# Attention inside a transformer layer: the product with V taken for two key chunks at a time, with the softmax sums right behind it

**Profile.** How to read it: one execution, slowest core, us unless ns; L and a number is a source line. 1 busy time by engine, 2 the same in 40 slices (tenths; PEclk the granted TensorE clock), 3 DMA queues, 4 the chain that set the end, 5 groups by cost and what they waited for, 6 DMA issues and landing times.

```text
span 1204.6 us, 16588 instructions
## 1 busy us (share of the span) xinstructions
PE 1136.9 (94%) x5810; PEld 750.0 (62%) x5810; DVE 729.6 (61%) x1194; ACT 550.8 (46%) x960; POOL 496.1 (41%) x296
## 2 busy tenths in 40 slices
PE   7998799999999999999999878889999999999996
PEld 4785454545455454545544236677789999998874
DVE  1332585777767677776778358744356666664153
ACT  2211035565555556555565633343245666664125
POOL 0311237477674857758487873107300000002500
PEclk7999789999999999999999998989999999999997
DMA  4654324140332314132237333307247776775603
GB/s 152 232 202 129 89 54 106 36 106 10 75 93 62 80 36 117 33 77 56 62 80 192 125 100 107 100 18 226 51 105 208 211 213 207 224 202 122 100 1 140
DMA packets 151684, 136.57 MB, mean 113 GB/s; under 512 B 43121, under 2 KB 119153, under 8 KB 151360
## 3 DMA queue, kind: packets, MB, share of 16 engines
q1 hardware_dynamic: 143040, 113.45, 34.3%
q0 software_dynamic: 8576, 22.23, 6.5%
HBM read 79.72 MB, written 31.47 MB: 92 GB/s over the span
## 4 chain that ended last, share of the span: by engine, by line
PE 86%; DVE 5%; ACT 4%; issue 2%; SPq 1%; DMA 1%; POOL 0%; ACTq 0%; POOLq 0%; DVEq 0%
PE bank L690 26%; PE bank L780 11%; PE bank L928 11%; PE bank L814 11%; PE bank L827 10%; PE bank L768 8%; PE bank L835 4%; ACT prob L1130 2%; PE bank L697 2%; PE bank L724 1%; PE bank L721 1%; DVE mx L1355 1%; SPq L393 1%; ACT rows L1271 1%; DVE rows L1485 1%
## 5 line engine op out<-in xcount | busy, mean ns | idle before, releaser
L1355 DVE TENSOR_REDUCE mx<-bank 128x1 f32<-128x512 f32 x512 | 327.1, 681 | 143.4 <-PE bank L780 143.0
L1130 ACT ACTIVATE prob<-bank 128x512 f32<-128x512 f32 x512 | 286.4, 596 | 239.6 <-PE bank L814 235.3
L619 POOL TENSOR_TENSOR psum<-psum,prob 128x1024 f32<-128x1024 f32 x128 | 300.3, 2380 | 0.0
L780 PE MATMUL bank<-Ks,Qs 96*128 96x512 f32 x512 | 214.0, 441 | 14.0 <-DMA Qs<-plane_qhi 8.0
L814 PE MATMUL bank<-Qs,Ks 97*128 97x512 f32 x512 | 212.0, 421 | 11.4 <-ACT prob L1130 10.6
L780 PEld LDWEIGHTS bank<-Ks,Qs 96*128 96x128 f32 x512 | 99.0, 194 | 131.4 <-DVE mx L1355 65.5
L619 POOL TENSOR_TENSOR psum<-prob,prob 128x1024 f32<-128x1024 f32 x32 | 75.6, 2382 | 201.8 <-PE bank L835 160.7
L814 PEld LDWEIGHTS bank<-Qs,Ks 97*128 97x128 f32 x512 | 96.1, 190 | 78.4 <-ACT prob L1130 52.5
L827 PE MATMUL bank<-prob,V 128*32 128x512 f32 x1024 | 136.4, 605 | 0.9 <-ACT prob L1130 0.9
L669 POOL DMA_DIRECT2D oe_d<-oe_sb x16 | 8.7, 546 | 237.6 <-ACT oe_sb L1251 236.5
L768 PE MATMUL bank<-xThi,Wsl 128*128 128x512 f32 x256 | 103.7, 419 | 0.0
(11 more groups left out here) (213 smaller groups left out, 2132.4 us busy)
## 6 DMA issues: line engine op xcount, KB each, us to landing
raw<-in_L_ffn_W_dram SPq DMA_DIRECT2D x120, 256.0 KB, 3.4
Ks<-plane_khi SPq DMA_DIRECT2D x64, 128.0 KB, 2.3
Qs<-plane_qhi SPq DMA_DIRECT2D x64, 128.0 KB, 2.3
raw<-in_L_ffn_sw_dram SPq DMA_DIRECT2D x30, 256.0 KB, 3.6
xin<-in_L_attn_x_dram SPq DMA_DIRECT2D x16, 256.0 KB, 4.3
v_d<-v_sb POOLq DMA_DIRECT2D x16, 256.0 KB, 2.3
Wsl<-wt_d SPq DMA_DIRECT2D x16, 256.0 KB, 4.3
Ks<-plane_klo SPq DMA_DIRECT2D x32, 128.0 KB, 2.3
```

The lines of the kernel that those rows point to most:

```text
L619: po.tensor_tensor(psum[:, pr], (prob[0] if kc == 1 else psum)[:, pr], prob[kc % RING][:, pr], ALU.add).then_inc(sem("sum_done"), 1)
L780: mm = nc.tensor.matmul(dst, Qs[b][0:96, hh, q0:q0 + P], Ks[b][0:96, hh, part * 512:part * 512 + 512], start=True, stop=True)
L1130: ACTV(prob[kc % RING][:, hh, :], score_bank[i % SCORE], ACT.Exp, scale=SCALE).then_inc(sem("exp_done"), 1)
L1355: ins = RED(mx[(hf + ahead) % 2][:, 4 * hh + qt, part:part + 1], src, AX.X, ALU.max)
```

**Timings so far.**

| what | value |
|---|---|
| median of 3 runs | 1210.16 us (1209.59 to 1210.74) |
| the profiled execution's own time, and its span | 1206.2 us, 1204.6 us |
| TensorE (PE) busy | 1136.9 us, 94% of the span |
| VectorE (DVE) / ScalarE (ACT) / GpSimd (POOL) busy | 729.6 / 550.8 / 496.1 us |
| chain that ended last | PE 86%, DVE 5%, ACT 4%, POOL 0% |
| its part at the score, smax and V lines (L814, L780, L827) | 11%, 11%, 10% |
| its part at the sums (L835) and the projections (L768) | 4%, 8% |
| row maxima on VectorE (L1355) | 512 of 681 ns |
| exponentials on ScalarE (L1130) | 512 of 596 ns |

**Task.**

```python
# x: (2, 1024, 512) f32; 16 heads of 32; projections q, k, v, o with bias and a rank-16 update
scores = jnp.einsum('bhqd,bhkd->bhqk', q, k) * SCALE
attn = jax.nn.softmax(scores, axis=-1)
out = jnp.einsum('bhqk,bhkd->bhqd', attn, v)
...
x = _layernorm(x + attention(x))
x = _layernorm(x + moe(x))      # top-1 of 8 experts with capacity, and a shared expert
```

**Modification.** The product with V is no longer issued in every eighth. In eighths 0, 2, 4 and 6, after the second score tile, the products of the two chunks before are issued back to back. The late sums follow directly behind the pair in eighth 0, and the early sums directly behind the pair in eighth 2 (they were behind the fourth score tile of eighths 0 and 1). The other engines' programs are as they were.

```diff
-SUMS_AT = 1
+SUMS_AT = 2
...
             for kc in range(KC):
                 for i in range(HG):
                     score(v, HG * kc + i)
-                    if i == 1 and (kc or not v.first):
+                    if i == 1 and kc % 2 == 0 and (kc or not v.first):
+                        values(v, kc - 2)
                         values(v, kc - 1)
-                    if i == 3 and kc == 0 and not v.first:
-                        late_sums(v)
-                    if i == 3 and kc == SUMS_AT and not v.first:
+                        if kc == 0:
+                            late_sums(v)
+                    if i == 1 and kc == SUMS_AT and not v.first:
                         early_sums(v)
...
         def end(v):
+            values(v, -2)
             values(v, -1)
             late_sums(v)
             early_sums(v)
```

**Outcome.** The edit hardly moved the run time (+0.31%).

The change is a small loss. Median 1212.99 us (1203.40 to 1218.85, 34 runs) against 1209.82 us (1203.09 to 1215.73, 34 runs) for the kernel before, timed in turn on the same chips: ratio 1.0031, 95% interval 1.0018 to 1.0044. (A ratio here is taken over all runs of both kernels, so it can differ a little from that of the two medians.) The profiled execution took 1214.02 us, its span 1212.4 us. 1186 us, in a range of 1177 to 1202, had been forecast.

A forecast was written before the change was run, and what follows sets the result against it. TensorE was taken to bound attention. 94 joins at 0.33 us were to save 31 us, less 7 us for waits, 24 us faster: 1186 us predicted, range 1177 to 1202.

The forecast's parts named there:

- 7 us off for every wait: Attention: 7 us deducted from the gain because ScalarE, VectorE and GpSimd, starved or started later, would make TensorE wait.
- A join saves 0.33 us: TensorE in attention: an isolated block costs 1.19 us, a joined one 0.86 us, so each join saves 0.33 us.
- 94 joins, all on TensorE's path: Attention: six joins a half over 15 halves plus four at the ends save 31 us, all on TensorE's path.
- An estimate of 6.3 us for a light pair of eighths: Late in light halves: eight exponentials of 4.4 us, a pair's 1.9 us and the restart, less overlap; 6.7 us before.
- GpSimd's later start, mostly hidden by the next half's first block: GpSimd's ten adds of 2.38 us start some 1.5 us later; the next half's 3.7 us block mostly hides this.
- VectorE's row maxima, taken into the 7 us for the middle halves: Eighths 2 and 3: nine row maxima of 0.68 us and a reciprocal may hold TensorE 0.5 to 1 us, half the halves.

**Why the forecast was wrong.**

**The cause.** The change joins V products of two key chunks and the softmax sums into long blocks on TensorE. It costs 0.3% (1213.0 against 1209.8 us, ratio 1.0031) because it gains 7.5 us in the first 13 halves of attention and loses 11.7 us in the last three: with the new order in the first 13 halves alone the kernel took 1202.0 us, with it in the last three alone 1221.2 us, beside 1209.5 us for the kernel before. The joins gained so little because, outside the stretches filled with projections, the old short blocks had stood in times in which TensorE would have waited for ScalarE or VectorE anyway, and the long blocks starve those two. In the last three halves the joined V products cost 6.5 us when done alone (1214.7 against 1208.2 us) and the moved sums 4.1 us (1212.3 against 1208.2 us).

**The sum.** The forecast took 94 joins at 0.33 us, 31 us, all as TensorE's own time, and 7 us off for every wait that they would bring: 24 us faster. Measured, the kernel is 3.2 us slower, so by its own sum the waits, the clock and the joins that saved nothing cost some 34 us in place of 7.

**A join saves 0.33 us: right, where TensorE is full.** An isolated block costs 1.19 us and a joined one 0.86. In pairs of eighths filled with projections the time went from 9.29 to 8.93 us, as counted.

**94 joins, all on TensorE's path: wrong, and the largest error.** In eighths without projections TensorE is held by a round trip (the way of a score tile to ScalarE and of its bank back): a score may start only when the exponential two tiles back has freed one of two PSUM banks. The last half, which has nothing else between the scores, shows it barest. Timeline of PE (start us, us, operation, in brackets the idle time before it and its releaser) in the kernel before, one chunk at a time:

```profile
686.12 0.99 PE L814 MATMUL bank<-Qs,Ks 97*128 97x512 f32 x2 [0.45 <-ACT prob L1130]
687.04 1.07 PE L827 MATMUL bank<-prob,V 128*32 128x512 f32 x8
688.04 0.73 PE L814 MATMUL bank<-Qs,Ks 97*128 97x512 f32 x2
689.23 0.98 PE L814 MATMUL bank<-Qs,Ks 97*128 97x512 f32 x2 [0.45 <-ACT prob L1130]
690.14 1.06 PE L827 MATMUL bank<-prob,V 128*32 128x512 f32 x8
```

and in the changed kernel:

```profile
692.88 1.92 PE L827 MATMUL bank<-prob,V 128*32 128x512 f32 x16
694.73 0.73 PE L814 MATMUL bank<-Qs,Ks 97*128 97x512 f32 x2
695.92 0.99 PE L814 MATMUL bank<-Qs,Ks 97*128 97x512 f32 x2 [0.45 <-ACT prob L1132]
697.19 0.99 PE L814 MATMUL bank<-Qs,Ks 97*128 97x512 f32 x2 [0.28 <-ACT prob L1132]
698.38 0.99 PE L814 MATMUL bank<-Qs,Ks 97*128 97x512 f32 x2 [0.20 <-ACT prob L1132]
```

Before, every second round trip had a V block in it: from the scores at 686.12 over the block to those at 688.04 are 1.92 us. After, the second chunk's product adds 0.85 us to the block in front (1.85 instead of 1.00 us to the next score), and two pairs of scores follow each other with nothing between them, 1.27 us (695.92 to 697.19). That is 2.12 us in place of 1.92 or, over the whole pair of eighths, 6.42 in place of 6.20 us. The work of a V block had been free there: it filled a wait. In a half without projections (a light half), which has row-maximum tiles between the scores, the last pair of eighths comes out even, 6.71 and 6.70 us. Over a cycle of two halves, one with projections and one without, the joins brought 0.92 us where 3.96 had been counted; the shortfall is 3.0 us, and pairs of eighths without projections have 2.4 of it (1.25 in the one with the longest block, the others 0.30, 0.56 and 0.32; the 0.56 is 0.31 in four of six cycles), the last pair of the half with projections 0.56. The other three pairs came out within 0.1 us of the count.

The 1.25 us can be read as well. Under the block of V pair and late sums (193.75 to 197.32 us) ScalarE stood 3.52 us and VectorE 3.53 us. Then the sixteen matmuls to the next block took 5.20 us, with stops of 0.21 and 0.25 us of scores for exponentials; at the distances of full stretches they would take some 4.0 us (an estimate: 14 of 0.235 and two of 0.33 us). What ScalarE missed under the block TensorE waits for behind it.

**An estimate of 6.3 us for a light pair of eighths (one without projections), against 6.7 before: too small.** It laid eight exponentials end to end (4.4 us). The trace of before already showed 0.18 us of idle between every two of them beside the 0.97 us at the block. Measured were 6.63 to 6.91 us, against 6.65 to 6.71 before, so no gain was left. Is it ScalarE's speed? Not alone: with exponentials of half the width (390 instead of 596 ns) the new order brought no gain over the old that could be measured, 1206.0 against 1202.1 us; but there ScalarE stood 33.1 us for GpSimd's adds, so this does not clear its speed fully. The distance in tiles is a part that is shown: with five banks for scores in the last half a pair of eighths fell from 6.42 to 5.51 us. The rest, with 1.5 us of idle time of ScalarE at each block, fits a block that starts when only two tiles past it have been computed; that is argued from the order.

**GpSimd's later start, mostly hidden by the next half's first block: wrong in the last half, and not whole before it.** GpSimd's ten adds (23.4 us) of a half begin when the early sums have read their input, and the last half has no next block to hide them behind. The forecast priced this for a half in the middle. With the sums alone moved in the last three halves TensorE stood 3.67 us for GpSimd before its last block, 1.99 us before the change, and ran that block at half clock, 1.94 instead of 1.06 us; the kernel took 4.1 us more. The adds are not the only thing in that place: with the early sums put into eighth 0 of the last half, on top of the whole change, GpSimd was done 5.6 us too early and the kernel still took 1214.7 us. In the halves before (195 to 600 us) ScalarE stood 15.4 us for the adds in the changed kernel and 0.7 us in the kernel before; how much of that reached TensorE was not measured.

**VectorE's row maxima, taken into the 7 us for the middle halves: they hold TensorE in the fourteenth half too.** In all five traces with full exponentials and V pairs in the last three halves, TensorE stood 0.42 to 0.43 us and then 1.00 to 1.01 us for VectorE in the fourteenth half, the first of the last three; with the sums alone moved it had no such stop there. Timeline of PE with the V pairs alone:

```profile
646.80 0.66 PE L780 MATMUL bank<-Ks,Qs 96*128 96x512 f32 x1 [1.01 <-DVE mx L1361]
```

The half's last pair of eighths, which has this stop, took 8.86 us there (granted clock 0.88) and 7.52 us in the kernel before. At the same stop the granted clock fell, in each of the five traces. The mechanism was in the forecast, but for the middle halves, with 0.5 to 1 us in half of them.

**The clock: not in the forecast at all.** The granted TensorE clock in the window from 600 to 700 us, with what the kernels have in their last three halves:

| kernel | V in the last three halves | PE busy of 100 us | granted clock |
|---|---|---|---|
| before | one chunk at a time | 93.9 | 1.00 |
| changed | pairs | 91.1 | 0.93 |
| change in the last three halves only | pairs | 92.7 | 0.93 |
| V pairs only, there | pairs | 92.6 | 0.97 |
| change in the first 13 halves only | one chunk at a time | 94.2 | 1.00 |
| sums moved only, there | one chunk at a time | 93.0 | 1.00 |
| changed, with the last half's early sums in its eighth 0 | pairs | 91.7 | 0.90 |
| changed, with five score banks in the last half | pairs | 93.2 | 0.93 |
| short exponentials, old order | one chunk at a time | 91.1 | 1.00 |
| short exponentials, new order | pairs | 86.3 | 0.93 |

In this window every kernel with V pairs there fell to 1.2 GHz for a time, and none of the others did. That is one trace of each kernel, but all their executions together point the same way: over the whole program the changed kernel was granted 0.963 in the mean of 36 executions, the kernel with V pairs alone 0.964 and with the sums alone 0.969 (12 each), and the kernel before 0.971 beside these two (23). In the changed kernel the pair of eighths with the first such stretch began with a joined block of 3.64 us where 1.92 us was its time at 2.4 GHz.

The 6.5 us of the joined V products can be divided in part. Where attention ends, the trace with V pairs alone is 4.4 us behind that of the kernel before, counted from the fourteenth half's eighth 0. Two pairs of eighths of its last half fell into half clock (granted 0.71 and 0.84) and took 8.36 and 6.19 us; the changed kernel had the full clock in both and took 6.42 and 5.22 us. So half clock cost 2.9 us there, and more in the block of 2.52 us at 649.14 us. Where both kernels had the full clock and only scores and V blocks, a pair took 6.40 to 6.41 us with the join and 6.20 to 6.21 us without: 0.2 us each for the bare round trips. The stop for VectorE's row maxima is the third part.

The Trainium skill ("TensorE: Matmul & The Clock Gate", "A second HAM failure mode: psum-queue depth-cycling") tells of a bf16 kernel that cycles PSUM banks, with short idle times between groups of matmuls, and changes between half and full clock; the traces here agree in the two levels and in that no idle time over 1.01 us stood on TensorE in the 10 us ahead of the first fall. They also show that bank cycling with short waits is not enough: the kernel before has it too and kept the full clock from 600 to 700 us.

**Boundaries.** The Trainium skill ("TensorEngine Tiling (Array Packing)", "Key Properties") says that a change of tiling mode drains TensorE. The trace fits that, though it shows no drain itself. From a score to a block of 32-row outputs are 0.33 us, and again 0.33 us from the first matmul behind the block to the next, where two neighbours without a block are 0.23 to 0.24 us apart; and the block's eight matmuls take 1.00 us instead of 0.86. Together that is about the 0.33 us of a join, which the forecast rightly saw, and wrongly counted 94 times.

**What to carry to other kernels.**

Before blocks of work on one engine are joined, look at what each block now covers: a wait of a two-bank round trip may sit inside it, and its work is then free where it stands. Count a saving for each kind of stretch, by start-to-start distances at the same places, and not for the whole stage from the share of the critical chain; here only three of eight pairs of eighths gave what was counted. And price the last round of a pipeline by itself: what the next round hides elsewhere (here GpSimd's adds) is in the open there.

**What the runs showed of the hardware.**

The busy share of TensorE did not foretell the clock. With short exponentials in the old order it was busy 91.1 of the 100 us from 600 on and had the full clock; in the changed kernel it was busy 91.1 us as well and was granted 0.93, with half clock at 639 to 645 and at 673 to 680 us. Ahead of the first fall stood idle times of 0.43 and 1.01 us for VectorE, ahead of the second a row of waits of 0.45, 0.27 and 0.19 us for ScalarE in each pair of eighths; before the change the same waits of 0.45 us came once per eighth and the clock held. In all five traces with full exponentials and V pairs in the last three halves the first fall came at the same place of the program, at the stop of 1.00 to 1.01 us for VectorE; before the change and with the sums alone moved that stop was absent and the clock held. Whether the stop brings the fall was not tested. What in the arrangement decides it stays open.
